# Dual attention block: the order in which GpSimd issues the stores of the output

## The edit

The list of GpSimd's steps is put in another order. Its other steps keep their order among themselves; every `st` step is placed where its output tile is complete, in the order of the images, where before twelve of the sixteen stand behind the last `x1l` of the list, ten of them from `st.3.0.0` on, the first store of the last image. No other line changes.

```diff
--- before.py
+++ after.py
@@ -84,9 +84,9 @@
     fo.3.1.1 foTL
 """.split()
 POOL_ORDER = """
-    rstd.0 x0n.0.1 x0l.1.1 x0l.1.0 rstd.1 xnl.1.0 xnl.1.1 x1l.0.0 x1l.0.1 xnl.2.0 xnl.2.1 x1l.1.0 x1l.1.1 xnl.3.0
-    xnl.3.1 st.1.0.1 x1l.2.0 st.1.0.0 st.0.0.1 st.0.1.1 x1l.2.1 x1l.3.0 st.1.1.1 st.0.1.0 st.3.0.0 st.3.0.1 st.2.1.1
-    st.3.1.0 st.2.1.0 st.0.0.0 st.2.0.1 st.3.1.1 st.2.0.0 st.1.1.0
+    rstd.0 x0n.0.1 x0l.1.1 x0l.1.0 rstd.1 xnl.1.0 xnl.1.1 x1l.0.0 x1l.0.1 xnl.2.0 xnl.2.1 x1l.1.0 st.0.0.1 st.0.0.0
+    x1l.1.1 st.0.1.0 st.0.1.1 xnl.3.0 xnl.3.1 st.1.0.0 st.1.0.1 x1l.2.0 x1l.2.1 st.1.1.1 st.1.1.0 x1l.3.0 st.2.0.0
+    st.2.0.1 st.2.1.0 st.2.1.1 st.3.0.0 st.3.0.1 st.3.1.0 st.3.1.1
 """.split()
 SP_ORDER = """
     Tx11 XD.0.0 Tx1 XD.0.1 Tx3 XE.0 Tx5 XD.1.0 Tx5 XD.1.1 Tx8 XE.1 Tx6 XD.2.0 Tx2 XD.2.1 Tx9 XD.3.0 Tx1 XE.2 Tx1 XD.3.1 Tx7 XE.3 Tx5
```

## The computation

```python
# block 0: group norm, spatial attention with 256 channels, residual
h = group_norm(x, gn_w, gn_b)
q, k, v = conv1x1(h, wq, bq), conv1x1(h, wk, bk), conv1x1(h, wv, bv)
w = softmax(einsum('bcq,bck->bqk', q, k) / sqrt(C))
x = x + conv1x1(einsum('bqk,bck->bcq', w, v), wo, bo)
# block 1: channel attention and spatial attention, added
att = einsum('bcn,bdn->bcd', x, x)
feat_e = einsum('bcd,bdn->bcn', softmax(max(att) - att), x)
att_s = softmax(einsum('bkn,bkm->bnm', conv1x1(x, wb, bb), conv1x1(x, wc, bc)))
feat_p = einsum('bcm,bnm->bcn', conv1x1(x, wd, bd), att_s)
out = (beta * feat_e + x) + (alpha * feat_p + x)
```

## Baseline

| what | value |
|---|---|
| time, median of 3 runs | 399.25 us (398.16 to 399.31) |
| the profiled execution: its time, its span | 400.23 us, 398.5 us |
| TensorE matmuls (PE) busy | 385.1 us, 97% |
| VectorE (DVE) busy | 295.0 us, 74% |
| ScalarE (ACT) busy | 264.3 us, 66% |
| GpSimd (POOL) busy | 47.3 us, 12% |
| DMA, all queues | 48.93 MB, mean 123 GB/s |
| DMA from 392 to 396 us | 342 and 355 GB/s in its two halves |
| store `out_dram<-x` of GpSimd, 256 KB | x15, median 2.8 us from issue to landing |
| transpose `land<-pieces` | x64, median 3.8 us to landing |
| transpose `et<-e_parts` | x4, median 3.0 us to landing |
| granted TensorE clock | full in all 40 slices |

### Profiler output for the unedited kernel

The page is one execution under the profiler, slowest core; times in us unless marked ns, Lnnn a source line. Parts: engine busy times, 40 slices in busy tenths (PEclk is TensorE's granted clock), DMA queues, the critical chain, the costliest instruction groups (busy, mean ns, idle before and its releaser), DMA issues.

```text
span 398.5 us, 5718 instructions
## 1 busy us (share of the span) xinstructions
PE 385.1 (97%) x2046; PEld 199.1 (50%) x2046; DVE 295.0 (74%) x507; ACT 264.3 (66%) x401; POOL 47.3 (12%) x45
## 2 busy tenths in 40 slices
PE   7799999999999999999999999999999989999995
PEld 3455644446454544454565444454454544555444
DVE  5999997765897977558898858365769794989611
ACT  3436876777698765588696768448667687866700
POOL 2400131202000800100000300411000300000013
PEclk9999999999999999999999999999999999999999
DMA  7800637279036475652564527579345397275845
GB/s 244 317 2 0 136 77 158 54 165 154 0 81 158 94 156 113 115 105 53 131 136 106 132 54 158 129 136 191 52 97 114 98 213 163 59 151 125 179 123 184
DMA packets 159203, 48.93 MB, mean 123 GB/s; under 512 B 155940, under 2 KB 156904, under 8 KB 159176
## 3 DMA queue, kind: packets, MB, share of 16 engines
q1 hardware_dynamic: 157776, 44.51, 50.9%
q0 software_dynamic: 1248, 4.06, 2.9%
q10 hardware_dynamic: 152, 0.00, 0.0%
HBM read 5.58 MB, written 4.19 MB: 25 GB/s over the span
## 4 chain that ended last, share of the span: by engine, by line
PE 80%; DVE 10%; ACT 5%; issue 2%; POOL 1%; DMA 1%; SPq 0%; POOLq 0%; DVEq 0%; ACTq 0%
PE sum_ps L1045 13%; PE sum_ps L1047 13%; PE sum_ps L1046 13%; PE score_ps L1045 11%; PE score_ps L1047 10%; PE score_ps L1046 10%; PE score_ps L1180 3%; PE score_ps L1208 2%; DVE negmax L843 2%; DVE pieces L639 2%; PE score_ps L1287 1%; ACT exps L472 1%; DVE bn_raw L874 1%; DMA et<-e_parts 1%; PE score_ps L1194 1%
## 5 line engine op out<-in xcount | busy, mean ns | idle before, releaser
L639 DVE SCALAR_TENSOR_TENSOR pieces<-exps,recip,pieces 128x1024 f16<-128x1024 f32 x64 | 89.5, 1409 | 6.2 <-ACT pieces L484 5.9
L843 DVE TENSOR_REDUCE negmax<-score_ps 128x1 f32<-128x1024 f32 x64 | 77.8, 1216 | 15.0 <-PE score_ps L1180 8.2
L484 ACT ACTIVATE pieces<-exps,recip 128x1024 f16<-128x1024 f32 x64 | 72.1, 1138 | 17.5 <-DVE recip L851 14.2
L472 ACT ACTIVATE exps<-score_ps,negmax_s,block 128x1024 f32<-128x1024 f32 x32 | 38.3, 1198 | 22.9 <-DVE negmax_s L844 21.5
L472 ACT ACTIVATE exps<-score_ps,negmax_s,scales 128x1024 f32<-128x1024 f32 x32 | 38.3, 1198 | 18.8 <-DVE negmax_s L844 12.5
L1045 PE MATMUL score_ps<-xn_h,g_h 128*128 128x512 f16 x128 | 48.5, 379 | 0.3 <-DVE g_l L636 0.3
L1045 PE MATMUL sum_ps<-land,v_h 128*128 128x512 f16 x128 | 48.5, 379 | 0.0
L1047 PE MATMUL score_ps<-xn_h,g_l 128*128 128x512 f16 x128 | 48.5, 379 | 0.0
L1046 PE MATMUL score_ps<-xn_l,g_h 128*128 128x512 f16 x128 | 48.5, 379 | 0.0
L1047 PE MATMUL sum_ps<-land,v_l 128*128 128x512 f16 x128 | 48.5, 379 | 0.0
L1046 PE MATMUL sum_ps<-land,v_h 128*128 128x512 f16 x128 | 48.5, 379 | 0.0
(11 more groups left out here) (240 smaller groups left out, 688.6 us busy)
## 6 DMA issues: line engine op xcount, KB each, us to landing
x<-in_x_dram SPq DMA_DIRECT2D x8, 512.0 KB, 4.6
out_dram<-x POOLq DMA_DIRECT2D x15, 256.0 KB, 2.8
land<-pieces SPq DMA_TRANSPOSE x64, 3.8
x<-in_L_conv_wk_dram SPq DMA_DIRECT2D x1, 256.0 KB, 4.8
x<-in_L_conv_wq_dram SPq DMA_DIRECT2D x1, 256.0 KB, 5.1
x<-in_L_conv_wo_dram SPq DMA_DIRECT2D x1, 256.0 KB, 5.4
x<-in_L_conv_wv_dram SPq DMA_DIRECT2D x1, 256.0 KB, 5.7
land<-in_L_conv_wd_dram SPq DMA_DIRECT2D x1, 256.0 KB, 5.8
```

The source lines that it names most:

```text
L472: act.activation(exps[:, n % DEPTH, :], score_ps[s][:, :], ACT.Exp, bias=negmax_s[:, at], scale=unit_of(use), accum_out=rowsum[:, at]).the ...
L484: act.activation(pieces[:, n % DEPTH, 0, :], exps[:, n % DEPTH, :], ACT.Copy, scale=recip[:, n % RING:n % RING + 1]).then_inc(high_piece, 1)
L639: return dve.scalar_tensor_tensor(dst, src, scale, high_part, ALU.mult, ALU.subtract)
L843: link(dve.tensor_reduce(negmax[:, at], ps[:, :], AX.X, ALU.max, negate=True))
```

## On the chip

Slower: a run takes 0.56% more time than it did.

| | before | after |
|---|---|---|
| median, 6 runs each | 398.74 us (398.16 to 399.31) | 400.87 us (400.15 to 402.1) |
| ratio | 1 | 1.0056, interval [1.0042, 1.0070] |
| profiled execution: time, span | 400.23 us, 398.5 us | 401.37 us, 399.5 us |
| stores issued in the last 20 us of the span, with the quarter of SyncE | 11 | 5 |
| last quarter store, issue to landing | 2.6 us | 1.9 us |

The changed kernel is 2.1 us slower; the prediction had its time 0.4 us above that of before. The first view is GpSimd's timeline after: columns are start, time, what, and in brackets the idle time before it with what ended it.

What follows compares the result with a forecast made beforehand. The prediction took TensorE, busy for 385.1 of 398.5 us, to bound the kernel. It summed 399.25 - 0.3 (tail) + 0.7 (stores near 365 us) = 399.65 us and predicted 399.7 us, range 398.4 to 401.6.

Steps and rivals of the forecast that it cites:

- GpSimd's idle time makes its own waits free: GpSimd, 12% busy, is idle where the moved stores go, so holding it for output sums should delay no subtraction.
- the one near 365 us: Two 256 KB stores at about 365 to 366 us, beside transposes TensorE needs; loss between nothing and 1.5 us.
- in like case: Score transposes behind the channel transpose, which was expected at about 367.4 us and read by TensorE at 367.55 us.
- The price of the pair: Near 365 us: 512 KB at some 340 GB/s is 1.5 us of DMA; TensorE's loss taken as 0.7 us.
- a warning in its own rows: After three stores from 253.35 us, the next transpose took 6.7 us to land against a median of 3.8 us.
- The tail: At the end, emptying the queue ahead of SyncE's last quarter store gives back about 0.3 us, perhaps 0.5 us.
- The other pairs: Pairs of stores from about 150, 199, 249 and 295 us, counted as nothing.
- the 0.3% that had been called the likeliest: Whole kernel: a time within 0.3% of before, given a chance of 0.6.
- the side that had been given 0.28: Whole kernel: the changed kernel is slower, given a chance of 0.28.
- The late start: Rival in the experiments, at the kernel's start: later input loads and some 3 us of dropped clock alone cost 2 us.
- That the issue of the stores costs, and not their bytes: Rival in the narrow-store experiment, near 370 us: the wait of 1.3 to 3.1 us stays, ratio 1.004 to 1.006.

## Review

### Why the prediction was right in its range and wrong in its sizes

**The main cause.** The changed order issues two stores of 256 KB, those of image 2 half 1, at 366 us, in the same microsecond as SyncE issues a DMA transpose of attention pieces that TensorE needs next. That transpose lands 5.6 us after its issue in place of 3.8 us (7.3 us in another execution), half a microsecond of slack is used up, and TensorE, which is 97% busy, stands for 1.34 to 3.05 us. The order of before with this one pair moved there took 401.31 us, where before took 398.93 us; the changed order with this one pair moved behind the transposes took 398.03 us against 401.04 us with the pair at 366 us. The kernel went from 398.74 to 400.87 us.

**What bounds, and where the path is thin.** The prediction said that TensorE bounds, that GpSimd's idle time makes its own waits free, and that of the places where stores move to, the one near 365 us has too little slack. All of this held. GpSimd's waits for output sums grew from 92.2 to 158.0 us and delayed nothing that shows.

**Which transfer is hit.** Near 365 us SyncE issues two kinds of DMA transpose that TensorE waits on: that of the channel attention, and those of the attention pieces, called score transposes. The prediction put the channel transpose first and the score transposes "in like case". The channel transpose, issued 1 us ahead of the stores, landed in 2.9 us and cost nothing. The one behind it, issued 0.4 us after the first store, took all of the loss.

**The price of the pair: the step that failed.** What the two stores cost TensorE was taken as 0.7 us, between nothing and the 1.5 us that 512 KB take at 340 GB/s. Measured at full clock (the executions with a mean granted clock of 0.997 or more), the mean spans of the changed kernel with the pair at 366 us and with it behind the transposes, at 382 us, are 398.4 and 396.1 us, a price of 2.3 us, above even the 1.5 us. The order of before gives the same: the pair moved early took its mean span from 397.2 to 398.8 us, and this is 1.6 us after a gain of some 0.7 us at the end, where its last matmul began 3.8 us before the end of the span and not 4.5 us. The estimate took the stores as if the DMA engines carried them at the rate of the closing stretch, with nothing else there. But from 364 to 370 us the engines were already busy throughout in the trace of before. In the windows view the last two columns are the DMA share (above 1 where packets overlap) and GB/s:

```profile
364.00:366.00 2.00, 2.00 (x18) 1.56 (x16) 1.75 (x4) 1.24 (x2) 0.00 (x0) 1.00 1.27 286
366.00:368.00 2.00, 2.00 (x17) 1.38 (x16) 2.00 (x2) 1.15 (x1) 0.00 (x0) 1.00 1.03 232
368.00:370.00 2.00, 2.00 (x11) 0.94 (x10) 1.93 (x5) 1.55 (x4) 0.00 (x0) 1.00 1.23 277
```

In the trace of the changed kernel one store of the pair took 5.1 us to land and the other 3.3 us, against 2.3 and 2.5 us for the next two, issued together at 383 us. The landing of the transpose, issue to landing, grew by 1.8 us in one execution and 3.5 us in another; what makes it differ that much with the same stores beside it is not shown. The prediction had a warning in its own rows: behind three stores from 253 us a transpose took 6.7 us, 2.9 us more than the median, and this was not carried over into the price.

**The granted clock: a term left out, its cause in part open.** In the execution of the changed kernel with the 3.05 us wait, the granted clock fell from 2.4 to 1.2 GHz one microsecond after TensorE had resumed, stayed there from 373 to 376.5 us, and took another 1.7 us. Over all timed executions of the changed kernel, 9 of 18 had a mean clock of 0.996 or less and were 1.6 us longer, against 5 of 53 of before; half of 1.6 us is 0.8 us in the average. How much of this is due to the stores is not shown. With the pair behind the transposes, and so without the wait, 4 of 12 executions had the lower clock as well. Of the four traces with a mean clock of 0.996 or less only this one has the fall behind the wait; the other three (the changed kernel, the kernel before, the changed order with the pair behind the transposes) have it at the start, from 19 or 20 us on, where it cost some 1.2 us and no store is near.

**The tail.** The prediction took the emptier end as a gain of 0.3 us, as the shortest landing of any store was 2.3 us, and "perhaps 0.5 us". It was 1.0 us: from the start of the last matmul the span went on for 4.5 us before and for 3.5 us after, 0.7 us of which is the landing of SyncE's last store, of 128 KB (1.9 us in place of 2.6 us); where the other 0.3 us lie is not shown. The shortest landing of the trace was no floor for the last store: it came from stores of twice the size, issued by another engine, and which of the two counts is not shown.

**The other pairs.** The pairs at about 150, 199, 249 and 295 us were counted as nothing, and the one of image 2 half 0, at 348 us, was not named. In the medians nothing is found: with this one pair behind the transposes, all others in the places of the change, the kernel took 398.03 us against 398.93 us for before, which the 1.0 us of the tail explains (in its trace too the span ended 3.5 us after the start of the last matmul). But the place at 348 us is thin as well. In the trace of that kernel a transpose beside the two stores landed in 6.0 us, in place of 4.3 us before, and TensorE waited 0.53 us for it; in four other traces with the same stores it did not wait.

**The sum.** At full clock 397.2 - 1.0 + 2.3 = 398.5 us, against the measured 398.4 us. The 2.3 us are themselves a difference of two of these spans, so the only thing this sum tests is that the tail is worth 1.0 us and the other pairs nothing. The lower clock adds 0.8 us on average, and 0.2 us to before; the mean spans of all executions are then 1.8 us apart (399.2 and 397.4 us), and the medians of the times 2.1 us. The prediction, 399.65 us, had -0.3 and +0.7 in the places of -1.0 and +2.3, and nothing for the clock: it forecast a change of +0.4 us, and +2.1 us was measured. The time lay within 398.4 to 401.6 us, but beyond the 0.3% that had been called the likeliest, on the side that had been given 0.28. That it lay inside is in part luck. The two errors have opposite signs, and with the tail as predicted and the pair and the clock as measured the sum is 399.25 - 0.3 + 2.3 + 0.8 = 402.05 us, outside the range.

**Rivals.** The late start in the first profile of the changed kernel (2.5 us) looked like the whole loss. It is chance: the kernel before, run again, had 1.3 us of it, by a low clock at the start, and the same time as before (ratio 0.9995), and the moves of one pair, which touch nothing in the first 360 us, gave and took the whole loss. The 1.83 us wait near 328 us in the first trace of before did not come back in its second. That the issue of the stores costs, and not their bytes, is refuted: with both stores issued in the early place, as many rows but 32 KB each (the other 448 of 512 columns left out of the output), the ratio to before was 0.9978. With one full store early, the other moved late, it was 0.9991 and the wait 0.42 us.

The Trainium skill, page "DMA: Bandwidth & Descriptors", section "Issuing engines are not separate DMA queues", says that DMAs issued by ScalarE, SyncE or GpSimd run on the same 16 DMA engines in the end and interleave. The trace agrees: GpSimd's stores and SyncE's transposes are in different queues (q0 and q1 of the profile), and 512 KB in the one delayed the other by 1.8 to 3.5 us.

### What to carry to other kernels

A store that nobody waits for is still not free: it takes DMA time from transfers that somebody does wait for. Before moving stores out of a tail, look for the transfers that will be under way at each new place and how long before its use each of them lands; here one place of six had half a microsecond, and the stores of that place alone had to go behind the burst of transposes (a second place cost 0.5 us in one trace of five). Spreading the others was worth 1.0 us, so the best order of those tried is neither the one before nor the one after, and two profiles of single executions would have pointed to the wrong cause: run the same kernel twice before reading a difference of 2 us out of two traces.

### What the runs showed of the hardware that was not expected

- Stores issued beside a transpose delayed it by more than their own bytes take at the 340 GB/s of the closing stretch: 512 KB, 1.5 us at that rate, by 1.8, 2.1 and 3.5 us in three traces; 256 KB, 0.75 us, by 0.9 us; 64 KB, 0.2 us, by 0.4 us (landing 5.6, 5.9, 7.3, 4.7 and 4.2 us against 3.8 us).
- A wait of 3.05 us in the middle of a stream of matmuls at 2.4 GHz was followed, one microsecond after the stream had resumed, by 3.5 us at 1.2 GHz. Waits of 1.34 and 1.67 us at the same place were followed by none in their traces.
- A store of 128 KB issued by SyncE with little beside it landed in 1.9 us, one of 256 KB issued by GpSimd in 2.3 us at best.
